# A transformer block on one core: the passage from attention to feed-forward reordered, statistics later, and a new order of work within an attention round

### What does this kernel compute?

```python
# x: (B=128, N=32, D=128) float32, 16 heads of 8, D_FF = 512
ada = (c @ W_ada + b_ada)[:, None, :]
shift1, scale1, gate1, shift2, scale2, gate2 = split(ada, 6)
h = layernorm(x) * (1 + scale1) + shift1
Q, K, V = h @ Wq + bq, h @ Wk + bk, h @ Wv + bv          # split in 16 heads
attn = softmax(Q K^T / sqrt(8))
x = x + gate1 * ((attn @ V) @ Wo + bo)
h = layernorm(x) * (1 + scale2) + shift2
return x + gate2 * (gelu(h @ W1 + b1) @ W2 + b2)
```

### Which lines change?

The order of instructions changes on four engines, one semaphore is split in two, and a one-column GELU is added. On GpSimd the low parts of W1 and W2 are made in rounds 5 and 6 and no longer both in round 6, and the statistics (rstd) of unit u are made directly before its normalization, with unit 11 behind the low part of unit 10. On TensorE the scores of a round come after the first transposes, the branch and attention transposes later, and three products of the passage change places. On ScalarE the high parts of W1 and W2 are made in rounds 4 and 5, the table of GELU is loaded by a small instruction ahead of the last copies of transposed probabilities, and these and the last copy of the attention stand earlier among the GELUs. On VectorE the statistics and the gate stand at the start of a round, and the statistics of the feed-forward units are made one round later.

```diff
 # GpSimd
-                if t == NS - 1:
-                    rstd_units(NS + 3)
+                if t == 5:
+                    pool.wait_ge(ff_whi_ready, 1)
+                    pool.tensor_tensor(w1_lo[:, :], w1_sb[:, :], w1_hi[:, :], ALU.subtract).then_inc(ff_wlo_ready, 1)
                 if t == 6:
                     pool.wait_ge(ff_whi_ready, 2)
-                    for lo, whole, hi in ((w1_lo, w1_sb, w1_hi), (w2_lo, w2_sb, w2_hi)):
-                        pool.tensor_tensor(lo[:, :], whole[:, :], hi[:, :], ALU.subtract).then_inc(ff_wlo_ready, 1)
+                    pool.tensor_tensor(w2_lo[:, :], w2_sb[:, :], w2_hi[:, :], ALU.subtract).then_inc(ff_wlo_ready, 1)
...
             def feed(t):
-                if t == 0:
-                    normalize(NS + 3)
-                elif t > 1 and t + 11 < UNITS:
-                    if t + 11 > UNITS - 3:
-                        rstd_units(t + 11)
+                if 0 < t < UNITS - 11:
+                    rstd_units(t + 11)
                     normalize(t + 11)
                 shift(t + 10)
+                low_of_h(t + 10)
                 if t == 0:
-                    rstd_units(NS + 4)
-                    normalize(NS + 4)
-                    rstd_units(NS + 5)
-                low_of_h(t + 10)
+                    rstd_units(NS + 3)
+                    normalize(NS + 3)
 # TensorE, attend(t)
                 prob_transposes(n - 1, 0)
                 if t > 1:
-                    branch_transposes(t - 2)
+                    scores(n)
                 xn_transposes(t + 2)
                 prob_transposes(n - 1, 1)
...
                 else:
-                    pe.wait_ge(ff_wlo_ready, 2)
+                    pe.wait_ge(ff_wlo_ready, 1)
                     pe.wait_ge(k_ready, NS - 1)
                     up(0, 0)
+                if t > 1:
+                    branch_transposes(t - 2)
                 values(n - 1)
                 scores(n + 1)
 
                 prob_transposes(n, 0)
-                attn_transposes(t - 1)
                 if t + 1 < NS:
                     project_v(t + 1)
+                else:
+                    pe.wait_ge(vx_ready, NS)
+                    up(0, 1)
+                attn_transposes(t - 1)
                 prob_transposes(n, 1)
                 if t + 2 < NS:
                     project_k(t + 2)
-                if t + 1 == NS:
-                    pe.wait_ge(vx_ready, NS)
-                    up(0, 1)
                 out_project(t - 1)
                 values(n)
-                if t + 1 < NS:
-                    scores(n + 2)
...
             values(PAIRS - 1)
+            up(1, 0)
             down(0, 1)
-            up(1, 0)
             attn_transposes(NS - 1)
 # ScalarE
-                exps(n)
-                if t + 1 < NS:
-                    take_q(t + 1)
+                if t > 1 and t + 1 < NS:
+                    take_q(t + 1)
+                exps(n)
...
+                if t == 4:
+                    act.wait_ge(w1_in, 16)
+                    high_of_weights(w1_hi, w1_sb)
                 if t == 5:
-                    act.wait_ge(w_late_in, 32)
-                    high_of_weights(((w1_hi, w1_sb), (w2_hi, w2_sb)))
+                    act.wait_ge(w2_in, 16)
+                    high_of_weights(w2_hi, w2_sb)
...
+            nc.scalar.activation(gelu_table[:, :], zeros[:, :], ACT.Gelu)
+            take_probT(PAIRS - 1, 0)
             gelu(0, 0)
-            take_probT(PAIRS - 1, 0)
             take_probT(PAIRS - 1, 1)
             gelu(0, 1)
             gelu(0, 2)
+            take_attnT(NS - 1)
             gelu(0, 3)
-            take_attnT(NS - 1)
 # VectorE
+            def all_stats(t):
+                if t < 5:
+                    stats_in(t + 3)
+                    finish_stats(t + 3)
+                else:
+                    dve.wait_ge(x2_ready, t - 4)
+                    for j in range(SB):
+                        group_stats(t - 5, j)
+                    finish_stats(NS + t - 5)
+
             def attend(t):
                 n = 2 * t
+                if t > 1:
+                    all_stats(t)
+                    gate1(t - 2)
+                    normalize_heads(n - 2)
                 less_max(n)
                 if t > 1:
                     add_attention(t - 2)
...
-                if t > 3:
-                    dve.wait_ge(x2_ready, t - 3)
-                    group_stats(t - 4, 0)
-                    group_stats(t - 4, 1)
...
                 less_max(n + 1)
                 if t + 1 < NS:
                     v_blocks(t + 1)
-                if t < 4:
-                    stats_in(t + 4)
-                    finish_stats(t + 4)
-                else:
-                    group_stats(t - 4, 2)
-                    group_stats(t - 4, 3)
-                    finish_stats(NS + t - 4)
-                gate1(t - 1)
-                normalize_heads(n)
...
-                if t == 1 or t == 2:
-                    later_stats(UNITS - 3 + t, NS - 3 + t)
+                if t < 4:
+                    later_stats(UNITS - 4 + t, NS - 4 + t)
```

More of the change, by code:

```diff
@@ L69, in dit_block @@
         ident = sb("ident", [P, P])
-        zeros = sb("zeros", [P, 1])
+        zeros, gelu_table = sb("zeros", [P, 1]), sb("gelu_table", [P, 1])
         bn = sb("bn", [P, GROUPS, 6])
@@ L108, in dit_block @@
         x0_in = [sem(f"x0_in{i}") for i in range(2)]
-        (cond_in, ada01_in, ada25_in, wk_in, wq_in, wv_raw_in, wo_in, w_late_in) = map(sem, (
-            "cond_in", "ada01_in", "ada25_in", "wk_in", "wq_in", "wv_raw_in", "wo_in", "w_late_in"))
+        (cond_in, ada01_in, ada25_in, wk_in, wq_in, wv_raw_in, wo_in, w1_in, w2_in) = map(sem, (
+            "cond_in", "ada01_in", "ada25_in", "wk_in", "wq_in", "wv_raw_in", "wo_in", "w1_in", "w2_in"))
         rows_in = [sem(f"rows_in{i}") for i in range(2)]
@@ L245, in _ @@
                 if t == 3:
-                    sp.dma_start(w1_sb[:, :], W1).then_inc(w_late_in, 16)
+                    sp.dma_start(w1_sb[:, :], W1).then_inc(w1_in, 16)
                 if t == 4:
                     sp.dma_start(w2_sb[:, :].rearrange("p (c d) -> p c d", c=FC),
-                                 W2.rearrange("(c p) d -> p c d", p=P)).then_inc(w_late_in, 16)
+                                 W2.rearrange("(c p) d -> p c d", p=P)).then_inc(w2_in, 16)
             for t in range(NS - 1):
@@ L520, in down @@
             def down(t, c):
+                if c == 0 and t == 0:
+                    pe.wait_ge(ff_wlo_ready, 2)
                 if c == 0 and t > 1:
@@ L789, in high_of_h, with high_of_weights @@
                 nc.scalar.activation(h_hi[u % 2][:, :], hT[u % 2][:, :], ACT.Copy).then_inc(hhi_ready, 1)
-            def high_of_weights(parts):
-                for hi, whole in parts:
-                    nc.scalar.activation(hi[:, :], whole[:, :], ACT.Copy).then_inc(ff_whi_ready, 1)
+            def high_of_weights(hi, whole):
+                nc.scalar.activation(hi[:, :], whole[:, :], ACT.Copy).then_inc(ff_whi_ready, 1)
             def gelu(t, c):
@@ L851, in attend @@
                     copy_h(3)
+                if t > 1 and t + 1 < NS:
+                    take_q(t + 1)
                 exps(n)
-                if t + 1 < NS:
-                    take_q(t + 1)
                 if t == 1:
+                    take_q(2)
                     act.wait_ge(s_ps, 2)
@@ L1074, in _ @@
             v_blocks(1)
-            stats_in(4)
-            finish_stats(4)
             def out_bias():
@@ L1106, in attend @@
                     out_bias()
+                if t == 1:
+                    stats_in(4)
+                    finish_stats(4)
                 less_max(n + 1)
@@ L1110, in attend @@
                     v_blocks(t + 1)
-                if t < 4:
-                    stats_in(t + 4)
-                    finish_stats(t + 4)
-                else:
-                    group_stats(t - 4, 2)
-                    group_stats(t - 4, 3)
-                    finish_stats(NS + t - 4)
-                gate1(t - 1)
-                normalize_heads(n)
             for t in range(1, NS):
                 attend(t)
+            gate1(NS - 2)
+            normalize_heads(PAIRS - 2)
             add_attention(NS - 2)
@@ L1131, in _ @@
             low_of_hid(0, 0)
-            later_stats(UNITS - 4, NS - 4)
+            later_stats(UNITS - 5, NS - 5)
             scale_h(NS + 2)
@@ L1137, in _ @@
             low_of_hid(0, 3)
-            later_stats(UNITS - 3, NS - 3)
+            later_stats(UNITS - 4, NS - 4)
             gate1(NS - 1)
```

### Where does the old version spend its time?

How to read it: one execution, slowest core, us unless ns; L and a number is a source line. 1 busy time by engine, 2 the same in 40 slices (tenths; PEclk the granted TensorE clock), 3 DMA queues, 4 the chain that set the end, 5 groups by cost and what they waited for, 6 DMA issues and landing times.

```text
span 157.2 us, 5430 instructions
## 1 busy us (share of the span) xinstructions
PE 143.7 (91%) x2135; PEld 105.5 (67%) x2135; DVE 133.6 (85%) x299; ACT 116.3 (74%) x190; POOL 109.1 (69%) x121
## 2 busy tenths in 40 slices
PE   5977878979999999999999899799999999989992
PEld 5743356756767767778676667587688788858861
DVE  4897997897899899999999968997989986847863
ACT  1889746766986878868987559788497868498950
POOL 8799996555694765947758979799259797936000
PEclk9999999999999999999999999999999999999999
DMA  4860363056555456455454300000022020202213
GB/s 140 254 192 2 75 138 79 10 123 161 90 126 107 75 143 102 87 132 88 92 87 72 81 4 0 4 0 0 12 57 71 0 67 0 67 0 71 67 45 90
DMA packets 13543, 11.83 MB, mean 75 GB/s; under 512 B 1855, under 2 KB 11342, under 8 KB 13518
## 3 DMA queue, kind: packets, MB, share of 16 engines
q1 hardware_dynamic: 12158, 10.24, 29.5%
q10 hardware_dynamic: 1360, 1.25, 2.7%
HBM read 3.35 MB, written 2.10 MB: 35 GB/s over the span
## 4 chain that ended last, share of the span: by engine, by line
PE 50%; POOL 24%; issue 8%; ACT 7%; DVE 5%; ACTq 5%; POOLq 0%
PE ps_p L474 7%; PE ps_s L464 7%; PE ps_o L488 6%; POOL hT L323 4%; POOL h_lo L327 4%; POOL xn L310 4%; POOL xn L304 4%; PE ps_b L506 3%; ACTq L184 3%; POOL rstd L273 3%; PE ps_b L512 2%; PE ps_x L412 2%; PE ps_q L419 2%; PE ps_q L422 2%; PE ps_q L420 2%
## 5 line engine op out<-in xcount | busy, mean ns | idle before, releaser
L982 DVE TENSOR_TENSOR hid_lo<-hid,hid_hi 128x512 fp32r<-128x512 f32 x32 | 26.7, 839 | 8.1 <-ACT hid L801 7.9
L775 ACT ACTIVATE probT<-ps_p 128x512 f32<-128x512 f32 x32 | 19.1, 598 | 15.1 <-PE ps_p L474 14.4
L327 POOL TENSOR_TENSOR h_lo<-hT,h_hi 128x512 fp32r<-128x512 f32 x14 | 18.3, 1305 | 11.1 <-ACT h_hi L789 11.1
L474 PE MATMUL ps_p<-ident,prob 128*128 128x128 f32 x128 | 20.3, 281 | 3.5 <-ACT probT L775 3.5
L323 POOL TENSOR_TENSOR hT<-hT,adaT 128x512 f32<-128x512 f32 x15 | 17.4, 1158 | 7.0 <-DVE hT L917 6.4
L933 DVE TENSOR_REDUCE smax<-ps_s 128x32 f32<-128x1024 f32 x16 | 19.5, 1222 | 3.1 <-PE ps_s L464 2.5
L474 PEld LDWEIGHTS ps_p<-ident,prob 128*128 128x128 f32 x128 | 13.9, 140 | 12.3 <-issue 10.8
L940 DVE TENSOR_TENSOR sdif<-ps_s,smax 128x1024 f32<-128x1024 f32 x16 | 19.5, 1222 | 0.5
L464 PE MATMUL ps_s<-kexp,qT 64*32 64x256 f32 x512 | 17.7, 382 | 2.0 <-ACT kexp L724 0.8
L273 POOL TENSOR_TENSOR rstd<-var,minus_half 128x4 f32<-128x4 f32 (+1 forms) x17 | 17.7, 1041 | 1.5 <-DVE var L1016 0.5
L310 POOL TENSOR_TENSOR xn<-xn,rstd 128x512 f32<-128x512 f32 x15 | 16.6, 1106 | 1.1
(11 more groups left out here) (171 smaller groups left out, 357.6 us busy)
## 6 DMA issues: line engine op xcount, KB each, us to landing
kexp<-kTm SPq DMA_DIRECT2D x49, 64.0 KB
vexp<-vx SPq DMA_DIRECT2D x32, 72.0 KB, 2.5
x_sb<-in_x_dram SPq DMA_DIRECT2D x7, 256.0 KB, 4.1
out_dram<-x_sb SPq DMA_DIRECT2D x7, 256.0 KB, 2.3
w_sb<-in_L_cond_W_dram SPq DMA_DIRECT2D x2, 256.0 KB, 3.2
kexp<-kTm ACTq DMA_DIRECT2D x7, 64.0 KB
x_sb<-in_x_dram SPq DMA_DIRECT2D x2, 128.0 KB, 2.9
wada_sb<-in_L_cond_W_ada_dram ACTq DMA_DIRECT2D x1, 256.0 KB, 4.0
```

What stands on the lines that cost most here:

```text
L327: pool.tensor_tensor(h_lo[u % 2][:, :], hT[u % 2][:, :], h_hi[u % 2][:, :], ALU.subtract).then_inc(hlo_ready, 1)
L474: last = nc.tensor.transpose(ps_p[:, g * P:(g + 1) * P], prob[n % 2][:, o:o + P], ident[:, :])
L775: nc.scalar.activation(probT[n % 2][:, j, :], ps_p[:, :], ACT.Copy).then_inc(probT_ready, 1)
L982: nc.vector.tensor_tensor(hid_lo[:, c, :], hid[:, c, :], hid_hi[:, c, :], ALU.subtract).then_inc(hid_lo_ready, 1)
```

### What were the times without the change?

| | |
|---|---|
| time, median of 2 runs | 159.52 us (159.5 to 159.54) |
| the profiled execution's own time | 159.05 us |
| its span | 157.2 us |
| granted TensorE clock | 1.00 in every stretch |
| busy: PE, PEld, DVE, ACT, POOL | 143.7, 105.5, 133.6, 116.3, 109.1 us |
| chain that ended last, by engine | PE 50%; POOL 24%; issue 8%; ACT 7%; DVE 5%; ACTq 5% |
| POOL L327, h_lo, mean of one | 1305 ns |
| POOL L304 and L310, the two steps of xn | 1085 and 1106 ns |
| POOL L273, rstd | 1041 ns |
| ACT L800 and L801, the two GELUs of a chunk | 689 and 691 ns |

### Did it help?

Change in run time: +1.9%.

| | before | changed |
|---|---|---|
| median | 160.05 us | 163.42 us |
| lowest to highest, executions | 159.45 to 161.97, 10 | 162.27 to 167.96, 11 |
| ratio to the kernel before (interval 95%) | 1 | 1.0189 (1.0146 to 1.0231) |
| the profiled execution, its span | 159.05, 157.2 us | 162.84, 161.0 us |

The changed kernel is slower by 1.9%, about 3.0 us (0.0189 x 160 us); between the two profiled executions the difference is 3.8 us. The ratios in this document leave out single executions that took over 1.5% more than the fastest of the same kernel; the medians and ranges keep them.

A forecast was written before the change was run, and what follows sets the result against it. TensorE was taken to pace the attention rounds and GpSimd the later stretch. A 3.2 us delay on GpSimd's chain, less 1.4 us back, gave 159.5 + 1.8 = 161.3 us, range 157.9 to 163.4.

The forecast's parts named there:

- The attention rounds: Six rounds paced by TensorE: scores behind the first transposes add a switch between small and full matmuls, 0.1 us each, 0.6 us lost.
- The passage's two stalls: End of attention into feed-forward: splitting the weights' low parts and copying probabilities first give back 1.6 us, 1.0 us with the rounds.
- Unit 11 late on GpSimd: Feed-forward stretch: unit 11 is normalized only after the low part of unit 10; its low part ends at 119.4 us, before 118.2.
- A further rstd on the chain for unit 13: GpSimd, feed-forward stretch: a further variance and rstd, 0.66 and 1.33 us, lie on the chain for unit 13.
- What less contention gives back: GpSimd's operations take 1.04 us with VectorE idle, up to 1.5 us otherwise; 1.4 us back over four units.
- The other side: Strongest case against the forecast: GpSimd stays fast throughout, the later stretch stays TensorE-bound, the passage's 1.6 us remain: 157.9 us.

### Why was the prediction right in direction and short in size?

The main cause is one place in GpSimd's list. The changed kernel puts rstd and normalization of unit 11 (a unit is one tile of 512 tokens in one layer norm) behind the low part of unit 10, and that instruction waits 5.2 us for ScalarE while GpSimd, which works in order, stands idle. TensorE then waits 2.6 us for unit 11. With only these two steps moved ahead of the waiting one, the kernel took 159.84 us, ratio 0.9999 to the kernel before; with GpSimd's new order alone, in the kernel before, the ratio was 1.0335, more than the whole change, which stays open. The measured loss of the full change was 1.9%, about 3.0 us.

- **The attention rounds.** The prediction held that they are paced by TensorE and would lose 0.1 us each. The first half was right, the loss did not come: the second values product of the fifth round starts at 75.90 us before and at 75.89 after. The next round lost 0.52 us (85.12 and 85.64), and the last won 1.37 us (96.22 and 95.37). Of that 0.73 us is TensorE's wait for the low parts of the weights; the rest came with the new order of its work and was not isolated.
- **The passage's two stalls.** The passage is the stretch that ends attention and starts feed-forward. Its two waits of TensorE, for the low parts of the weights and for the last copy of probabilities, were forecast to give 1.6 us back, 1.0 us with the rounds' loss. Both waits went, and the transposes of unit 10 came 1.78 us earlier. The step that failed is that the later engines inherit this. The high part of unit 10 came only 0.28 us earlier (108.28 and 108.00 us, its end), where the prediction put it at 107.3: the copy of the attention had been put ahead of a GELU that was ready, and ScalarE waited 1.76 us for it. With the statistics early, undoing that order brought the high part 1.60 us earlier, 0.47 us of which was there upstream already, and the kernel took 158.83 us, ratio 0.996, against 0.9981 without the undoing; in the time the two are not set apart clearly.
- **Unit 11 late on GpSimd.** The prediction named this and summed it to 1.2 us at the low part of unit 11 (119.4 against 118.2 us). The mechanism was right, and this term was mis-sized: it ended at 121.19, 2.96 us late. Of the 1.8 us between, 0.7 is the late high part of unit 10, and 0.9 the last piece, shift to low part, which took 3.96 us (117.23 to 121.19) instead of 3.1: ScalarE makes the high part of unit 11 only after two GELUs, which waited 0.43 us for a product that TensorE issues behind the delayed transposes. The transposes left 1.78 us late (113.83 against 112.05), and the low part came back 2.96 us late. By the trace the delay was passed on through TensorE and ScalarE back to GpSimd, and the prediction had followed GpSimd alone. TensorE's half clock has a share in it: with TensorE kept busy and its clock at 1.00, that last piece took 3.48 us.
- **A further rstd on the chain for unit 13.** Forecast at 2.0 us. In the trace variance and rstd of unit 13 took 1.76 us (121.17 to 122.93) ahead of the low part of unit 12, near the forecast.
- **What less contention gives back.** Forecast at 1.4 us over four units, and too large: the normalization of unit 13 took 0.79 us less than before, the shift of unit 12 took 0.46 us more, and from unit 12 to unit 13 another 0.47 us came back, so 0.8 us. It also isn't VectorE at work that makes GpSimd slow: in the kernel before VectorE was busy for 9.39 of the 10.00 us from 68.30 us, and GpSimd's two steps of xn there took 1.04 us each (75.39 and 76.51 us).

Taken together, the delay was 2.96 us at the end of the low part of unit 11, 4.27 at the start of that of unit 12 and 3.80 from unit 13 to the end. So 161.3 us was forecast, 1.8 us above 159.5, where 3.0 us were lost by the ratio and 3.8 us between the profiled spans, and most of what is missing lies in the term of unit 11. Within that term two errors partly cancel, which was luck: the transposes of unit 10 came 0.8 us earlier than forecast, and 1.5 us of their lead were gone at the high part, where none was forecast to go. The chance of 0.70 for a time within 2% came true narrowly, with an interval that reaches to 2.3%.

- **The other side.** That GpSimd would stay fast and the passage's gain remain, 157.9 us, did not come. Even the best of the experiments stands at 158.83 us.
- **The half clock.** The prediction didn't see it. TensorE's granted clock was 0.50 from 113.8 to 116.8 us after its wait, which is the level of 1.2 GHz; from 111.2 to 113.8 us TensorE had been busy for 0.04 us. The Trainium skill, "TensorE: Matmul & The Clock Gate", What's actually happening, says that "the default state is throttled, and activity releases the throttle"; the trace agrees, as the low clock followed the idle stretch. With TensorE kept busy there by unused transposes, the kernel had clock 1.00 throughout and a ratio of 1.0170 instead of 1.0189, so by the ratios the clock carried 0.3 us, which their intervals don't set apart from nothing; between the two traces it was 0.5 us from the transposes of unit 10 to the low part of unit 14.

Where the rest of the passage's gain went, with statistics early and the order of GELU and copy undone, was read from the traces and not isolated. The low part of unit 11 started 1.77 us earlier than in the kernel before, that of unit 12 only 0.94. Between them GpSimd waited 1.23 us for VectorE, before the change not at all: VectorE came to unit 12 2.43 us after the start of its transposes (117.10 to 119.53), before 1.73 us (118.43 to 120.16), with two subtractions of 2.82 us together ahead of it. From there the lead stays, 0.93 us at the low parts of units 13 and 14, with those two 7.7 us apart in both kernels and the same wait of 0.56 us of TensorE. So GpSimd's pace keeps a lead that reaches it, and the lead was lost ahead of it.

### What carries over to other kernels?

On an engine that works in order, an instruction that is certain to wait belongs behind work that is ready and that another engine needs soon: here rstd and normalization of one unit, 4.3 us of work, behind a wait of 5.2 us cost 3.0 us, while the busy time of the engine that held it up fell by 1.2 us. A shorter busy time with a longer span was the mark of it here. What counted was the work that another engine needed soon, and not the idle time: with unit 11 put ahead of that one wait, GpSimd still idled 4.4 us for VectorE just before, and the loss was gone. When a delay is priced, follow it through the lists of all engines that wait for it: this one reached TensorE as 1.8 us and came back to GpSimd by way of ScalarE as 3.0 us, and a gain of 1.8 us upstream shrank to 0.3 us at the first engine that held ready work behind a wait.

### What did the runs show that was not expected?

- The same GpSimd instruction takes two times. The shift of 128 x 512 took 1.05 us at 117.19 and 1.50 us at 125.05 in the changed kernel. At 125.05 VectorE was busy with a subtraction of two tensors (0.98 us, alone 0.68). At 117.57 another such subtraction took 1.22 us while the shift kept its 1.05, so here either of the two was the one that paid. The Trainium skill, "GPSIMD Engine Reference", Key points, says that GpSimd shares its SBUF interfaces with VectorE and contends with instructions of two SBUF inputs; by that rule the long durations belong with such pairs, and the trace agrees: before and after the change each of GpSimd's steps of 128 x 512 on xn and hT that took over 1.2 us lay beside such a subtraction.
- A wait of 2.6 us of TensorE was followed by 3.0 us at half clock, and taking the half clock away won only about 0.3 us by the ratios, since GpSimd had work of its own until 117.23 us. Here the low clock lay nearly beside the path.
